# A repeated column and a repeated top are transposed instead of multiplied with the identity

### What is the reference?

```python
def _gat(inp, adj_mask, W, a):
    h = jnp.matmul(inp, W)
    F_ = h.shape[-1]
    f1 = jnp.matmul(h, a[:F_, 0])
    f2 = jnp.matmul(h, a[F_:, 0])
    e = jax.nn.leaky_relu(f1[:, :, None] + f2[:, None, :], ALPHA)
    if adj_mask is not None:
        e = jnp.where(adj_mask[None, :, :] > 0, e, NEG_INF)
    att = jax.nn.softmax(e, axis=2)
    h_prime = jnp.einsum('bij,bjf->bif', att, h)
    return jax.nn.elu(h_prime)
```

### What does the change do?

Both functions call TensorE's transpose where they called its matmul; the operands are the same, the broadcast column and the identity.

```diff
             def node_top(b, n):
                 dst = room(f_top[n], b)
                 after(pe, s_f2top[n], b, 1)
-                filled(nc.tensor.matmul(dst[:, 0:P], f2top[:, n:n + 1].to_broadcast([P, P]), ident[:, :],
-                                        start=True, stop=True), f_top[n], b)
+                filled(nc.tensor.transpose(dst[:, 0:P], f2top[:, n:n + 1].to_broadcast([P, P]), ident[:, :]),
+                       f_top[n], b)
 
             def f1_rows(b, n, hxt, evacuated, c):
                 dst = room(f_row[n], b, c)
                 after(pe, evacuated, b, evacuated.per)
                 for t in range(TC):
-                    last = nc.tensor.matmul(dst[:, t * P:(t + 1) * P], hxt[:, c * TC + t, 1:2].to_broadcast([P, P]),
-                                            ident[:, :], start=True, stop=True)
+                    last = nc.tensor.transpose(dst[:, t * P:(t + 1) * P],
+                                               hxt[:, c * TC + t, 1:2].to_broadcast([P, P]), ident[:, :])
                 filled(last, f_row[n], b, c)
```

### Where does the old version spend its time?

The page is one execution under the profiler, slowest core; times in us unless marked ns, Lnnn a source line. Parts: engine busy times, 40 slices in busy tenths (PEclk is TensorE's granted clock), DMA queues, the critical chain, the costliest instruction groups (busy, mean ns, idle before and its releaser), DMA issues. The chain is left out here.

```text
span 1191.7 us, 21897 instructions
## 1 busy us (share of the span) xinstructions
PE 1102.9 (93%) x8330; PEld 869.8 (73%) x8330; DVE 853.1 (72%) x2160; ACT 857.8 (72%) x1329; POOL 49.0 (4%) x40
## 2 busy tenths in 40 slices
PE   6989899999999999999999999999999997987874
PEld 4858678877788778877798777877788775755543
DVE  3957578776878668776888759786888767686553
ACT  1371388677967789677967789677877789678774
POOL 0000100010000100010000100010000100010000
PEclk9999999999999999999999999999999999999898
DMA  6010120003000200003000110002001110002000
GB/s 205 1 37 1 30 59 1 1 1 80 1 1 28 54 28 2 28 1 81 1 1 27 48 34 1 28 2 64 17 2 28 26 38 1 28 11 53 2 9 18
DMA packets 37541, 32.13 MB, mean 27 GB/s; under 512 B 3648, under 2 KB 30272, under 8 KB 37440
## 3 DMA queue, kind: packets, MB, share of 16 engines
q1 hardware_dynamic: 37440, 30.75, 9.3%
HBM read 13.96 MB, written 4.19 MB: 15 GB/s over the span
## 5 line engine op out<-in xcount | busy, mean ns | idle before, releaser
L1080 DVE CUSTOM_DVE_ANT_0 sm<-pscore,mask 128x1024 f32<-128x1024 f32 x256 | 313.0, 1223 | 196.8 <-PE pscore L451 105.9
L790 ACT ACTIVATE pt<-pturn 128x1024 f32<-128x1024 f32 x256 | 261.1, 1020 | 168.3 <-PE pturn L460 167.9
L460 PE MATMUL pturn<-ident,sm 128*128 128x128 f32 x2048 | 271.2, 276 | 32.8 <-ACT pt L790 31.7
L460 PEld LDWEIGHTS pturn<-ident,sm 128*128 128x128 f32 x2048 | 235.8, 142 | 82.6 <-issue 70.5
L782 ACT ACTIVATE sm<-sm,nb 128x1024 f32<-128x1024 f32 x256 | 292.7, 1144 | 0.0
L358 PE MATMUL px<-hx,pw 128*128 128x257 f32 x1024 | 239.9, 381 | 6.6 <-DVE xin L1061 4.9
L358 PEld LDWEIGHTS px<-hx,pw 128*128 128x128 f32 x1024 | 188.4, 190 | 38.8 <-DVE xin L1061 7.8
L451 PE MATMUL pscore<-kst,qst 96*128 96x512 f16 x512 | 154.8, 384 | 12.5 <-DVE mx L1080 10.3
L406 PE MATMUL px<-h2x,pw 128*128 128x129 f32 x1024 | 127.3, 276 | 3.7 <-DVE hx L917 2.5
L406 PEld LDWEIGHTS px<-h2x,pw 128*128 128x128 f32 x1024 | 122.6, 192 | 9.4 <-DVE hx L917 2.9
L474 PE MATMUL po<-pt,vs 128*32 128x256 f32 x2048 | 118.7, 384 | 1.2 <-ACT pt L790 1.2
(11 more groups left out here) (129 smaller groups left out, 1135.2 us busy)
## 6 DMA issues: line engine op xcount, KB each, us to landing
el<-in_x SPq DMA_DIRECT2D x8, 512.0 KB, 4.4
pt<-in_adj SPq DMA_DIRECT2D x1, 4096.0 KB, 15.8
xin<-in_x SPq DMA_DIRECT2D x8, 512.0 KB, 4.0
qst<-xin SPq DMA_DIRECT2D x32, 128.0 KB, 2.7
kst<-rrep SPq DMA_DIRECT2D x32, 128.0 KB, 2.6
out_y<-on SPq DMA_DIRECT2D x16, 256.0 KB, 2.3
qst<-xin SPq DMA_DIRECT2D x32, 64.0 KB, 2.2
kst<-rrep SPq DMA_DIRECT2D x32, 64.0 KB, 2.0
```

The source lines that it names most:

```text
L460: last = nc.tensor.transpose(pturn[:, jt * P:(jt + 1) * P], sm[:, n % NS, jt * P:(jt + 1) * P], ident[:, :])
L790: nc.scalar.activation(pt[:, buffer, tile_of_pair, :], pturn[:, :], ACT.Copy).then_inc(s_kept.sem, 1)
L1080: nc.vector.tensor_tensor_reduce(out=sm[:, n % NS, :], in0=pscore[:, :], in1=mask[:, n // H, :], scale=1.0, scalar=-3.0e38, op0=ALU.add, o ...
```

### What were the times without the change?

| | |
|---|---|
| time, median of 3 runs | 1191.09 us (1189.06 to 1191.57) |
| time of the profiled execution | 1193.59 us |
| its span | 1191.7 us |
| TensorE matmul (PE) busy | 1102.9 us, 93%, 8330 records |
| TensorE weight load (PEld) busy | 869.8 us, 73% |
| VectorE (DVE) busy | 853.1 us, 72% |
| ScalarE (ACT) busy | 857.8 us, 72% |
| mean granted TensorE clock | 0.987 of full speed |

### What did the forecast say?

TensorE, busy 93% of the span, was taken to bound the kernel's middle. 0.45 + 0.1 = 0.55 us per batch, 4.4 us in all, less at the last batch, some tenths at the start: about 4.2 us, 1186.9 us (1181.5 to 1190.6).

### What happened to the run time?

The kernel needs nearly the same time, 0.27% less.

| | before | after |
|---|---|---|
| time, median of 20 runs | 1190.91 us (1189.06 to 1194.32) | 1187.80 us (1184.05 to 1191.23) |
| time of the profiled execution | 1193.59 us | 1187.66 us |
| its span | 1191.7 us | 1185.8 us |

The ratio is 0.9973, with a 95% interval of 0.9964 to 0.9983: 3.1 us fewer, of which the interval leaves room for 2.0 to 4.3. The mean granted clock of TensorE differs from execution to execution (0.983 to 0.991 after), and the time goes with it. Among executions of the same mean clock, 0.986, nine of before (in the runs of the experiments) average 1192.2 us and seven of after 1187.9 us, 4.3 us fewer; at 0.983 and at 0.989 the difference is 4.0 and 6.3 us.

What follows compares the result with a forecast made beforehand.

Steps and rivals of the forecast that it cites:

- the second half of the second layer's row: Second attention's row, behind the wait for VectorE's maximum: its saving of 4 x 0.112 = 0.45 us per batch is kept.
- 16 us of work: TensorE, whole kernel: 144 of 288 records go at 0.112 us each, 1.35%, if all lay on the path.
- The first half and the top of the second layer: Second attention, ahead of the second half: the 0.56 us saved per batch becomes more wait for VectorE's maximum.
- The first layer's 0.9 us: Slot 6: nearly all 0.9 us saved is lost, TensorE waiting for VectorE's masked tile before the second attention's eighth product.
- faster rival: Slot 6: the masked tile moves forward too and 10 us are kept; no separate chance given.
- slower one: After slot 30: VectorE and ScalarE free banks out of order, some 0.4 us new waiting per batch, 1194.3 us; no separate chance.
- one batch and some tenths: Start of the kernel: the prediction let it keep some tenths of a us beside the per-batch gain of 0.55 us.
- the first layer's top: First attention's top: keeps up to 0.11 us per batch, entered in the sum as 0.1 us.

### Why was the prediction right?

**The main cause.** Transposing makes 144 of 288 matmul records unnecessary, 16 us of TensorE's work at 0.112 us each, but two waits for VectorE stand in TensorE's order of work, each behind shortened places. What VectorE has to finish there hangs on work ahead of these places and comes no sooner, so that what they save becomes wait: the two waits grew from 3.1 to 12.5 us. In the middle only the second half of the second layer's row, behind the first of these waits, is kept, 4 x 0.112 = 0.45 us per batch; from there on all engines move forward together. The starts of the same instruction in the two traces part by 0.44 us more with each batch, six times. With that half alone transposed, the steps were the same and the kernel took 1188.7 us against 1191.3; with everything but that half transposed, there was no step at all, and the kernel took 1189.6 us against 1191.3.

**16 us of work go, and not 16 us of time.** The prediction took a float32 multiplication with the identity for two records and a transpose for one, from the counts of existing lines. It was so: 128 records became 64 for each layer's rows, at the same length, and TensorE's busy time fell by 15.4 us. The time fell by 3.1 us.

**The first half and the top of the second layer are lost to the wait for the maximum.** The prediction said that the 0.56 us per batch that they save become more wait in front of the second half, for VectorE's maximum. TensorE's wait there grew from 1.9 to 5.8 us over 7 batches, 0.56 us each.

**The first layer's 0.9 us are lost to the masked tile.** The prediction let the shorter row of slot 6 end in a wait for the tile that VectorE masks. This was the boldest step, since that masking was no wait of weight before (1.2 us in all for matmuls, and 0.15 us of a weight load in a middle batch). It holds: afterwards TensorE stood 0.87 us in front of the eighth product of the second attention, 6.7 us over 8 places. That this wait, and not the full ScalarE, takes the gain was shown by letting VectorE mask only 128 of that tile's 1024 columns: then the transposes were worth 1.15 us per batch instead of 0.44. The prediction's faster rival, that the masked tile moves forward as well, is refuted by the wait of 0.87 us. Its slower one, that the other engines free the banks out of step, did not come: no other wait of TensorE grew by more than 0.9 us.

**The sizes.** Predicted were 0.55 us per batch and 4.2 us in all; the trace has 0.44 us and 4.06 us by the last unit compared, and the timed runs 3.1 us (2.0 to 4.3). That 4.06 lies so near 4.2 is in part luck: 2.65 us are the six steps, and 1.42 us were there before them, where the prediction had one batch and some tenths. Of the 1.42 us, 0.27 lay ahead of the first changed instruction, and half-clock stretches at different places keep the rest from being told apart.

One term of the sum was too large: the first layer's top was to keep up to 0.11 us per batch, and kept nothing. What it saves is lost at once, to ScalarE and not to VectorE: the eight transposes behind it (line 460) started 0.42 us after the start of the top, before (601.86 and 602.28 us) and after (598.67 and 599.09), each time 0.15 us behind the end of ScalarE's copy out of PSUM (line 790), which frees their bank. It was so with that mask thinned as well (595.59 and 596.01 us).

One term was not foreseen: about 25 us after the start the shorter row is followed by a wait of 1.82 us instead of 1.39, and the granted clock falls to half for 3.4 us. From the start of the row to the first reciprocal it took 8.12 us (24.72 to 32.84) where it took 7.18 us before (25.15 to 32.33). Part of what the start gains is given back there; with that one row multiplied as before, the clock did not fall, and it took 7.25 us (25.18 to 32.43).

### What carries over to other kernels?

On a busy engine, follow a saving forward to the next wait of that engine: if what it waits for does not hang on the work that got shorter, the saving ends there, however busy the engine is. Here a wait of 0.15 us, of a weight load, marked such a place: the other engine was just in time. To find out what a wait hides, make the other engine's work smaller in the kernel before and in the one after, and compare the two.

### What did the runs show of the hardware?

- A float32 matmul with the identity was recorded as two matmuls and two weight loads of 191 ns, a float32 transpose of the same operands as one matmul of 272 ns and one weight load of 137 ns. Eight of either follow one another at about 0.11 us, so the transpose costs half. The Trainium skill, "TensorE: Matmul & The Clock Gate", section "Part 4: PE-mode transpose", gives about 275 ns for a 128x128 bf16 transpose within one kernel; the trace has nearly the same, 272 ns, for a float32 one.
- In the three profiles in which the first batch's first row is transposed, TensorE's granted clock was 0.51 to 0.57 in the stretch from about 27 to 30 us, its lower level of 1.2 GHz; in the four in which it is multiplied it was 1.00. In the kernel after TensorE had stood 0.81 us, done 9 transposes in 1.18 us and was in a wait of 1.82 us when the clock fell; before, it had stood 0.81 us, done 18 matmuls in their place in 2.24 us and then waited 1.39 us, and the clock stayed. Whether the transposes or the wait behind them let the clock fall was not told apart. The same section of the Trainium skill says that the full clock does not engage for transposes. From 100 to 980 us, where transposes stand among other matmuls (line 460 alone has 2048 of the kernel's 8186 records), the clock was 1.00 on average, so this trace does not bear the sentence out for such a mixture.
